# A graph convolution's first fused pass: own rows kept unscaled, the bias added as an outer product on TensorE

## The edit

With root = 1/dinv, `first_conv` on its `near` path (the one that runs here) now forms root times the row: the own row is added as it was stored, the sum over edges is no longer scaled, and b1 times root is a first matmul into `agg` with three rows (a split of the two factors: high x high, low x high, high x low). The length that divides the row scales along with it, so the lower bound of the length becomes root times 1e-12 (`m.tiny`). `own_part`, one VectorE operation for each tile, is gone from this path. `transform` makes the three rows of root once, in the layout of a row, and stores them; `first_conv` loads 512 columns of them for each group. In `count_degrees` only a name changes.

```diff
--- before.py
+++ after.py
...
@@ -370,6 +370,10 @@
         turned = ps("turned", [P, 4, 2, KD, P])
         product = ps("product", [P, 4, 2, D])
         w_in, w_split = sem("w_in"), sem("w_split")
+        root_hi, root_lo = sb("root_hi", [P, m.chunks, P], F32R), sb("root_lo", [P, m.chunks, P], F32R)
+        b1_hi, b1_lo = sb("b1_hi", [1, D], F32R), sb("b1_lo", [1, D], F32R)
+        root_ok, root_turned, root_split, root_out = (
+            sem(n) for n in ("root_ok", "root_turned", "root_split", "root_out"))
         rows_in = [sem(f"rows_in{b}_") for b in range(RING)]
         stored = [sem(f"stored{b}_") for b in range(RING)]
         stats_ok, mean_ok, var_ok, cent_ok, scale_ok = (
@@ -381,6 +385,10 @@
         block = ctx.enter_context(nc.Block())
 
         place = lambda b, h: (2 * b + h) % 4
+        whole = m.nt // P
+        parts = [(0, whole, P)] * (whole > 0) + [(whole, 1, m.nt - whole * P)] * (m.nt > whole * P)
+        turned_root = lambda k, wide, rows_k: product[0:rows_k, 3, :, :].rearrange(
+            "p a (k n) -> p (a k) n", n=P)[:, k:k + wide, :]
 
         @block.sync
         def _(sp):
@@ -398,12 +406,32 @@
                 sp.dma_start(edge_group(m.messages[0], g), out[:, b, :, :]).then_inc(stored[b], 16)
             for g in range(RING):
                 load(g, g)
+            sp.wait_ge(root_split, 2 * len(parts) + 2)
+            for r, part in enumerate((root_hi, root_lo, root_hi)):
+                for k, wide, rows_k in parts:
+                    sp.dma_start(m.root_rows[r, k * P * P:(k * P + wide * rows_k) * P].rearrange(
+                        "(k p n) -> p k n", p=rows_k, n=P), part[0:rows_k, k:k + wide, :].bitcast(F32)
+                        ).then_inc(root_out, 16)
+            for r, part in enumerate((b1_hi, b1_hi, b1_lo)):
+                sp.dma_start(m.b1_rows[r:r + 1, :], part[:, :].bitcast(F32)).then_inc(root_out, 16)
             loop(sp, m, group)
+            sp.wait_ge(root_out, 16 * (3 * len(parts) + 3))
             for b in range(RING):
                 sp.wait_ge(stored[b], 16 * slot_uses(m, b))
 
         @block.vector
         def _(dve):
+            dve.reciprocal(m.root[:, :], m.dinv[:, :]).then_inc(root_ok, 1)
+            dve.wait_ge(root_ok, 1)
+            dve.tensor_scalar(m.tiny[:, :], m.root[:, :], 1e-12, None, ALU.mult).then_inc(root_ok, 1)
+            dve.tensor_copy(b1_hi[:, :], m.b1[0:1, :]).then_inc(root_split, 1)
+            dve.wait_ge(root_turned, 1)
+            for n, (k, wide, rows_k) in enumerate(parts):
+                dve.tensor_copy(root_hi[0:rows_k, k:k + wide, :], turned_root(k, wide, rows_k)).then_inc(root_split, 1)
+                dve.wait_ge(root_split, 2 * n + 2)
+                dve.tensor_tensor(root_lo[0:rows_k, k:k + wide, :], turned_root(k, wide, rows_k),
+                                  root_hi[0:rows_k, k:k + wide, :].bitcast(F32), ALU.subtract).then_inc(root_split, 1)
+            dve.tensor_tensor(b1_lo[:, :], m.b1[0:1, :], b1_hi[:, :].bitcast(F32), ALU.subtract).then_inc(root_split, 1)
             dve.wait_ge(w_in, 16)
             dve.tensor_copy(w_hi[:, :, :], w[:, :, :]).then_inc(w_split, 1)
             dve.wait_ge(w_split, 1)
@@ -543,6 +571,12 @@
 
         @block.tensor
         def _(pe):
+            pe.wait_ge(root_ok, 1)
+            for k in range(m.chunks):
+                rows_k = min(P, m.nt - k * P)
+                done = pe.transpose(turned_root(k, 1, rows_k)[:, 0, :], m.root[:, k * P:k * P + rows_k], m.ident[:, :])
+            done.then_inc(root_turned, 1)
+            pe.wait_ge(root_split, 2 * len(parts) + 2)
             pe.wait_ge(w_split, 2)
 
             def turn(it, b, h):
@@ -606,9 +640,11 @@
         if near:
             got = sb("got", [P, EDGE_RING, D])
             src_now = sb("src_now", [P, RING, SLOTS], I32)
+            root_now = sb("root_now", [3, RING, GROUP])
             hot = sb("hot", [P, EDGE_RING, WINDOW, P])
             agg = ps("agg", [P, SLOTS, D])
             gathered = [sem(f"gathered{k}_") for k in range(EDGE_RING)]
+            root_in = [sem(f"root_in{b}_") for b in range(RING)]
             src_ok, placed, hot_ok, agg_ok = sem("src_ok"), sem("placed"), sem("hot_ok"), sem("agg_ok")
         else:
             sums = sb("sums", [P, RING, SLOTS, D])
@@ -637,6 +673,11 @@
                 if not near:
                     sp.dma_start(sums[:, b, :, :], edge_group(m.table[0], g)).then_inc(own_in[b], 16)
 
+            def load_root(g, b):
+
+                wait(sp, agg_ok, SLOTS * (g - RING + 1))
+                sp.dma_start(root_now[:, b, :], m.root_rows[:, bass.ds(g * GROUP, GROUP)]).then_inc(root_in[b], 16)
+
             def load_x(it, b):
                 ring_wait(sp, z2_stored, it, b, 16, uses_back=1)
                 sp.dma_start(base[:, b, :, :], edge_group(x_rows, RING * it + b)).then_inc(x_in[b], 16)
@@ -648,15 +689,21 @@
                     load_own(g + RING + 1, farther[1])
                 if later is not None:
                     load_x(*later)
+                if near and farther is not None:
+                    load_root(g + RING + 1, farther[1])
                 sp.wait_ge(out_ok, 2 * g + 2)
                 sp.dma_start(edge_group(m.messages[1], g), out[:, b, :, :]).then_inc(stored[b], 16)
                 sp.wait_ge(z2_ok, SLOTS * (g + 1))
                 sp.dma_start(one_group(z2_rows, g, D), base[:, b, :, :]).then_inc(z2_stored[b], 16)
+            for g in range(RING) if near else ():
+                load_root(g, g)
             for g in range(RING - 1):
                 load_own(g, g)
                 load_x(0, g)
             for g in range(RING - 1, RING + 1):
                 load_own(g, g % RING)
+            if near:
+                load_root(RING, 0)
             loop(sp, m, group)
             for b in range(RING):
                 sp.wait_ge(stored[b], 16 * slot_uses(m, b))
@@ -699,7 +746,7 @@
                 ring_wait(dve, own_in, it, b, per_own)
                 for j in range(SLOTS):
                     t = number(it, b, j)
-                    dve.scalar_tensor_tensor(own[:, b, j, :], own[:, b, j, :], m.dinv[:, bass.ds(t, 1)], m.b1[:, :],
+                    dve.scalar_tensor_tensor(own[:, b, j, :], m.b1[:, :], m.root[:, bass.ds(t, 1)], own[:, b, j, :],
                                              ALU.mult, ALU.add).then_inc(own_ok, 1)
 
             def first_result(it, b, h):
@@ -708,24 +755,26 @@
                 if h == 0:
                     wait(dve, turned_ok, 2 * (g - 1))
                     wait(dve, rooted, g - 1)
+                    if near:
+                        ring_wait(dve, own_in, it, b, per_own)
                 for j in (2 * h, 2 * h + 1):
                     t = number(it, b, j)
-                    dve.wait_ge(own_ok, t + 1)
                     if near:
                         dve.wait_ge(agg_ok, 2 * (2 * g + h) + 2)
-                    dve.scalar_tensor_tensor(cent[:, c, j, :], agg[:, j, :] if near else sums[:, b, j, :],
-                                             m.dinv[:, bass.ds(t, 1)], own[:, b, j, :],
-                                             ALU.mult, ALU.add).then_inc(cent_ok, 1)
+                    else:
+                        dve.wait_ge(own_ok, t + 1)
+                    dve.tensor_tensor(cent[:, c, j, :], agg[:, j, :] if near else sums[:, b, j, :],
+                                      own[:, b, j, :], ALU.add).then_inc(cent_ok, 1)
 
             def lengths(it, b):
                 g, c = RING * it + b, b % 2
                 dve.wait_ge(rooted, g + 1)
-                dve.tensor_scalar(safe[:, c, :], root[:, c, :], 1e-12, None, ALU.max).then_inc(made_safe, 1)
+                cols = bass.ds(g * SLOTS, SLOTS)
+                dve.tensor_tensor(safe[:, c, :], root[:, c, :], m.tiny[:, cols], ALU.max).then_inc(made_safe, 1)
                 dve.wait_ge(made_safe, g + 1)
                 dve.reciprocal(inverse[:, c, :], safe[:, c, :]).then_inc(inverted, 1)
                 dve.wait_ge(inverted, g + 1)
                 wait(dve, out_ok, 2 * (g - 3))
-                cols = bass.ds(g * SLOTS, SLOTS)
                 dve.tensor_tensor(factor[:, b, :], inverse[:, c, :], m.dinv[:, cols], ALU.mult).then_inc(factor_ok, 1)
                 dve.wait_ge(factor_ok, g + 1)
                 wait(dve, z2_ok, SLOTS * (g - 3))
@@ -763,7 +812,7 @@
                 if near and coming is not None:
                     sources(*coming)
                 second_base(it, b, 0)
-                if beyond is not None:
+                if not near and beyond is not None:
                     own_part(*beyond)
                 if far is not None:
                     first_result(*far, 1)
@@ -780,11 +829,13 @@
                 for b in range(2):
                     sources(1, b)
             for b in range(2):
-                own_part(0, b)
+                if not near:
+                    own_part(0, b)
                 for h in range(2):
                     first_result(0, b, h)
```

(14 more changed lines are left out.)

## What the kernel has to compute

```
deg  = segment_sum(ones, dst); dinv = rsqrt(max(deg, 1e-12)); norm = dinv[src] * dinv[dst]
def gcn_conv(h, W, b):                 # the edges, and one loop for each node
    return segment_sum((h @ W)[src] * norm[:, None], dst) + b
x1 = gcn_conv(layernorm(x), W1, b1)
x1 = x1 / maximum(norm2(x1, axis=-1), 1e-12)
x2 = gcn_conv(x1, W2, b2)
```

## Where the time went without the edit

| | before |
|---|---|
| runs | 4151.59 us (4146.16 to 4158.5) |
| profiled execution, its own time | 4159.53 us |
| its span | 4157.9 us |
| busy PE, PEld, DVE, ACT, POOL | 91%, 74%, 86%, 54%, 61% |
| mean granted TensorE clock | 0.973 of full speed |
| HBM traffic over the span | 199 GB/s |

### One profiled run, no edit

One profiled execution on the slowest core, in us unless ns is written; L12 is line 12 of the kernel. 1 busy time (PEld: TensorE's weight loads), 2 busy tenths in 40 slices (PEclk: granted clock), 3 DMA queues, 4 the chain that ended last, 5 costly groups with the idle time before them and its releaser, 6 DMA issues. The chain is left out here.

```text
span 4157.9 us, 106957 instructions
## 1 busy us (share of the span) xinstructions
PE 3801.5 (91%) x22502; PEld 3084.9 (74%) x22503; DVE 3561.8 (86%) x10009; ACT 2232.6 (54%) x7648; POOL 2517.8 (61%) x3432
## 2 busy tenths in 40 slices
PE   6599977888888888699999999999999969999999
PEld 2399966777777777566666666666666649999999
DVE  9899968999999999799999999999999945555555
ACT  0177744555555555566666666666666623333333
POOL 8577746676767667476666666666666613333333
PEclk9799988999999999899999999999999969999999
DMA  0188866777777777444444444444444437878886
GB/s 20 49 262 262 263 188 192 240 240 233 240 234 240 238 239 240 169 157 159 168 153 157 170 155 165 161 155 166 161 154 165 143 119 280 282 281 279 279 280 234
DMA packets 436675, 828.54 MB, mean 199 GB/s; under 512 B 32131, under 2 KB 335491, under 8 KB 411396
## 3 DMA queue, kind: packets, MB, share of 16 engines
q1 hardware_dynamic: 398852, 723.88, 51.4%
q0 software_dynamic: 37632, 102.81, 8.2%
HBM read 465.85 MB, written 360.71 MB: 199 GB/s over the span
## 5 line engine op out<-in xcount | busy, mean ns | idle before, releaser
L1553 PE MATMUL tokens_n<-weights_n,y 128*128 128x512 f32 x1564 | 735.4, 593 | 0.0
L909 PE MATMUL agg_n<-got_n,hot_n 128*128 x2352 | 561.9, 389 | 171.8 <-DVE cent_n L716 146.5
L909 PEld LDWEIGHTS agg_n<-got_n,hot_n 128*128 128x128 f32 x2352 | 433.6, 191 | 261.1 <-issue 208.9
L1807 POOL TENSOR_TENSOR o_base<-o_x,b_out 128x256 f32<-128x256 f32 x392 | 276.7, 735 | 496.6 <-DVE o_out L1822 448.5
L1335 POOL TENSOR_TENSOR weights_n<-expd_n,inv_total_n 128x512 f32<-128x512 f32 x392 | 456.5, 1165 | 117.1 <-DVE inv_total_n L1430 117.1
L1798 ACT ACTIVATE o_hi<-o_turned 128x512 fp32r<-128x512 f32 x392 | 234.1, 597 | 522.6 <-PE o_turned L1786 522.6
L808 POOL TENSOR_TENSOR base_n<-base_n,b 128x256 f32<-128x256 f32 x392 | 336.3, 859 | 273.9 <-ACT base_n L845 269.9
L1828 DVE TENSOR_TENSOR o_lo<-o_turned,o_hi 128x512 fp32r<-128x512 f32 x392 | 271.5, 693 | 266.1 <-ACT o_hi L1798 266.1
L1517 PE MATMUL agg_n<-got_hi_n,hot_n 128*128 x1176 | 454.7, 416 | 30.9 <-DVE got_n L1412 30.9
L801 POOL DMA_INDIRECT got_n<-messages,src_now_n x392 | 413.3, 1054 | 103.8 <-issue 46.9
L1296 ACT ACTIVATE expd_n<-logits_n,neg_top_n 128x64 f32<-128x64 f32 x1568 | 463.6, 307 | 0.0
(11 more groups left out here) (203 smaller groups left out, 11354.4 us busy)
## 6 DMA issues: line engine op xcount, KB each, us to landing
slice_weights<-weights_n SPq DMA_DIRECT2D x98, 1024.0 KB, 4.0
o_weights<-slice_weights SPq DMA_DIRECT2D x98, 1024.0 KB, 6.0
t_rows<-in_x SPq DMA_DIRECT2D x98, 512.0 KB, 4.4
messages<-t_out SPq DMA_DIRECT2D x98, 512.0 KB, 3.2
own_n<-messages SPq DMA_DIRECT2D x98, 512.0 KB, 5.3
base_n<-in_x SPq DMA_DIRECT2D x98, 512.0 KB, 5.6
messages<-out_n SPq DMA_DIRECT2D x98, 512.0 KB, 5.3
z<-base_n SPq DMA_DIRECT2D x98, 512.0 KB
```

Source lines behind the costliest of these rows:

```text
L909: done = pe.matmul(agg[:, j, :], hot[:, b * SLOTS + j, n, :], got[:, bass.ds(k, 1), :].rearrange("p a d -> p (a d)"), start=n == 0, stop=n ...
L1553: done = pe.matmul(tokens[c][:, :], m.y[0:rows, b % 2, j, c * P:(c + 1) * P], weights[0:rows, b, j, :], start=at == 0, stop=at == last_tile)
L1807: pool.tensor_tensor(base[:, b % 2, j, :], x1[:, b, j, :], m.b_out[:, :], ALU.add).then_inc(base_ok, 1)
```

## Measured

New time over old: 1.003, so close to no change.

| | before | after |
|---|---|---|
| runs, median (lowest to highest) | 4154.08 us (4146.16 to 4160.38) | 4166.59 us (4162.32 to 4170.66) |
| profiled execution, its span | 4157.9 us | 4163.2 us |
| busy PE, PEld, DVE, ACT, POOL | 91%, 74%, 86%, 54%, 61% | 95%, 75%, 82%, 54%, 60% |

The ratio is 1.003, 95% interval 1.002 to 1.0039: the change made the kernel 12.5 us slower, where 87 us faster was forecast.

The account below looks back on a forecast made before the run. VectorE was taken to bound the first pass at 11.03 us a group, with TensorE the limit after the change at 10.1 us, giving back 91 us. Sum: 4151.6 - 91 + 4 = 4065 us, range 4035 to 4115.

Parts of the forecast that it names:

- The step that failed: First pass, TensorE: four added matmuls of 256 columns a group start 0.12 us apart, adding 0.48 us a group.
- The size of the relief: First pass, VectorE: removing the own part takes off 2.57 us a group, leaving about 8.1 us, under TensorE.
- The step on TensorE's floor: First pass: TensorE's busy 9.44 us a group plus 0.48 gives 9.9 us; with 0.2 us of waits, 10.1 us.
- The main doubt: First pass: traffic would rise from 237 GB/s to about 259 GB/s, leaving the size of the gain in doubt.
- The step on the small terms: Root preparation in transform costs about 5 us, about offset by the pass's shorter start; 4 us for new small waits.
- The strongest way to the other side: First pass: loads already limited at 237 GB/s, stays 11.03 us a group, preparation and transfers add 15 us: 4167 us; slower 0.04.

## Afterwards

### Why the prediction was wrong

**The main cause.** The step that failed is the price of the new matmul. The forecast counted b1 times root, with three rows, as 0.12 us of TensorE, 0.48 us a group, because products of 256 columns start 0.12 us apart in the profile. In this kernel it costs 0.50 us. From the first to the last collecting matmul the first pass takes 1065.5 us with it and 870.5 us with the outer product left out (b1 is then missing from the result, so that kernel only serves to price it). That is 195 us of TensorE for 392 of them, four in each of the 98 groups, on the engine that had just become the limit. It took back all that relieving VectorE gave: before the change the pass took 1069.9 us.

**What the 0.50 us consist of.** The step from a 128-row matmul into the 3-row one is 0.09 us longer than its neighbours, the step out of it 0.19 us longer, and the first step between the 128-row matmuls that follow is another 0.10 us longer; 0.12 us are its own columns. All but the 0.12 us are gone when the same outer product is run over 128 rows, the other 125 zero. Nothing else changes but that the two tiles are zeroed once ahead of the loop: the pass takes 918 us, the outer product costs 0.12 us, just the forecast's figure, and the kernel 4016.12 us, ratio 0.9665 (0.9648 to 0.9681). The type isn't it: in float32 like its neighbours, but with three rows, the kernel took 4297.26 us, and each outer product 0.39 us more than the 0.43 of its two passes, where as float32r it took 0.38 more than its 0.12. So the cost belongs to a matmul with three rows among matmuls with 128. The Trainium skill, page TensorEngine Tiling (Array Packing), section Key Properties, says that changing the tiling mode drains TensorE; it gives no time for it and does not say that a plain matmul of three rows is such a change. The long steps on both sides of the 3-row matmul would agree with that, but no run here shows a drain as such, or at how many rows it begins.

**What was right.** VectorE did bound the first pass: with its own part gone TensorE waits for it no longer, and 57.5 us of waits in 400 us became none. TensorE did become the limit and can be kept fed: 400.00 of 400 us busy. The size of the relief was too large, though. VectorE was to fall from 10.7 to 8.1 us a group and fell to 8.96, because two of its smallest operations took longer (see the last section). That cost nothing, as a group took TensorE 10.9 us, or 9.4 with the outer product over 128 rows.

**The step on TensorE's floor.** The forecast took TensorE's busy time, 9.44 us a group, as what it needs. Without the outer product a group takes 8.88 us. The rest goes with the two waits for VectorE in each group. The last matmul ahead of a wait is shown as busy for 0.28 us, where its next would follow after 0.12, and the first step behind a wait is 0.10 us longer: 2 x 0.26 = 0.52 us a group that are gone with the waits. This error went the other way, and with the 0.12 us right the forecast of 4065 us would have been too high by 49.

**The main doubt** was traffic above 237 GB/s. It was no limit: 279 GB/s with the outer product over 128 rows and 291 GB/s without it, in the same stretch.

**The step on the small terms.** The preparation was put at 5 us, given back by the shorter start of the pass. With the preparation alone, unused, the kernel was 0.19% slower (interval 0.10 to 0.29%), some 8 us. Little of that is the preparation's own time: the first pass starts at 634.4 us without it and at 635.6 us with it. 6.7 us appear in the second pass, whose code is the same, and 5.4 of them are a longer wait of TensorE for ScalarE. In the trace of the changed kernel that pass is 12.7 us longer. The first pass starts 0.4 us later, 4.3 us are gained from there to the second one and 3.5 us behind it, 5.3 us of loss together; the medians are 12.5 us apart. So by these traces the change would, without the longer second pass, have come out as a small gain or as nothing. With the new tiles allocated and nothing else it does not happen (1617.5 us, 4156.20 us in all, ratio 1.0004). What in the added code does it stays open; its position in memory and the pace at which the engines enter the second pass were not tried apart.

**The strongest way to the other side** was named as 4167 us, and 4166.59 us came. That is a coincidence: it was to come from loads that arrive no sooner than at 237 GB/s, and the 279 and 291 GB/s refute that.

### What to carry to other kernels

Price a matmul by its neighbours' steps only if it has their number of rows. A three-row product in a stream of 128-row ones cost four times its columns here (no number of rows between 3 and 128 was tried). With its operands padded by zero rows once, ahead of the loop, it cost its columns alone, and the kernel gained 3.35% where the change as it stood lost 0.3%. Before taking busy time as the floor of an engine, look at the steps between starts in a stretch where it does not wait.

### What the runs showed of the hardware

- A float32r matmul of 3 x 256 between float32 ones of 128 rows took 0.50 us of TensorE, with 128 rows 0.12 us. The same with three rows in float32 took 0.82 us.
- The first step between float32 matmuls was 0.31 us instead of 0.216 behind a three-row matmul, and also behind a wait of TensorE; behind an outer product of 128 rows it was 0.216 with few exceptions.
- The granted clock was full (1.00) from 1100 to 1500 us in every kernel here, so none of the first pass's differences is a change of clock.
- The smallest operations of VectorE showed much more time in one kernel than in the other. The lower bound of the length, 128 x 4, took 302 ns in the mean before and 1214 ns after, where it is another operation with a second input; but the copy of 128 x 4 indices, which did not change, went from 219 to 1193 ns. Both after the change, from 1100 to 1500 us:
```profile
L773 DVE TENSOR_TENSOR safe_n<-root_n,tiny 128x4 f32<-128x4 f32 x37 | 44.9, 1214 | 0.0
L724 DVE COPY src_now_n<-src_i 128x4 int32 x37 | 44.1, 1193 | 0.0
```
In the timeline of the changed kernel each begins while GpSimd is in the middle of issuing a gather, here the copy:
```profile
1207.32 1.33 POOL L852 DMA_INDIRECT got_n<-messages,src_now_n  x1
1208.20 1.25 DVE L724 COPY src_now_n<-src_i 128x4 int32 x1
```
In the kernel before the copy falls between two such issues and takes 0.16 us in most groups, as at 1104.61 us, with issues from 1101.71 to 1102.68 us and from 1105.58 us on:
```profile
1104.61 0.16 DVE L677 COPY src_now_n<-src_i 128x4 int32 x1
```
That the issue is what holds them up is read from the times alone; no run tests it. This kept VectorE at 8.96 us a group (327.21 us over 36.5 groups) where 8.1 were forecast. It cost nothing here, since VectorE no longer set the pace.
